# Cross-attention: next scores between the second and third turning, inverse of the sums on ScalarE, VectorE's product behind its copies

### What does this kernel compute?

```python
x = x + jnp.tanh(g_xattn[0]) * _L0_xattn_ref(...)   # linear attention
x = x + jnp.tanh(g_ffn[0]) * _L0_ffn_ref(...)       # experts
x = x + jnp.tanh(g_xattn[1]) * _L1_xattn_ref(...)   # the part changed here
x = x + jnp.tanh(g_ffn[1]) * _L1_ffn_ref(...)       # two local layers

def _L1_xattn_ref(x_query, x_context, Wq, Wkv, Wp, bp, ln_g, ln_b):
    # 8 sequences of 256 queries and 256 keys, 16 heads of 16
    q = layernorm(heads(x_query @ Wq), ln_g, ln_b) * 4
    k = layernorm(heads(k_part(x_context @ Wkv)), ln_g, ln_b)
    attn = jax.nn.softmax(jnp.einsum('bhqd,bhkd->bhqk', q, k), axis=-1)
    out = jnp.einsum('bhqk,bhkd->bqhd', attn, v)
    return out @ Wp + bp
```

### What does the change do?

The scores of the next step are issued after two turnings instead of three. The inverse of the sums is no longer a reciprocal on VectorE but a logarithm and an exponential on ScalarE, after that tick's exponentials. VectorE's product follows its copies of heads 0 and 1 instead of standing before them. The counter of that work has three counts per chunk instead of two.

```diff
-        pv_ready, o_done = count("pv_ready", 1), count("o_done", 2 * C)
+        pv_ready, o_done = count("pv_ready", 1), count("o_done", 3 * C)
...
# TensorE, tick(p)
                         if is_step(g + p - 1):
-                            for j in range(3):
+                            for j in range(2):
                                 turn_probs(g + p - 1, j)
                         if is_step(g + p):
                             scores(g + p)
                         if is_step(g + p - 1):
-                            turn_probs(g + p - 1, 3)
+                            for j in range(2, N):
+                                turn_probs(g + p - 1, j)
...
# ScalarE
+                def invert_sums(g):
+
+                    unit, c = g // Q, g % Q // 2
+                    act.wait_ge(pv_ready.sem, pv_ready.at(g, 1))
+                    act.wait_ge(o_done.sem, o_done.at(unit, 3 * c))
+                    nc.scalar.activation(rec[:], ps_o[:, S:2 * S], ACT.Ln).then_inc(o_done.sem, 1)
+                    act.wait_ge(o_done.sem, o_done.at(unit, 3 * c + 1))
+                    nc.scalar.activation(rec[:], rec[:], ACT.Exp, scale=-1.0).then_inc(o_done.sem, 1)
...
                         if is_step(g + p):
                             for j in range(1, N):
                                 exps(g + p, j)
+                        if p == 0 and is_step(g - 1):
+                            invert_sums(g - 1)
+                        if p == 2 and is_step(g + 1):
+                            invert_sums(g + 1)
...
# VectorE
                 def finish_chunk(g):
 
                     unit, c = g // Q, g % Q // 2
-                    dve.wait_ge(pv_ready.sem, pv_ready.at(g, 1))
-                    nc.vector.reciprocal(rec[:], ps_o[:, S:2 * S]).then_inc(o_done.sem, 1)
-                    dve.wait_ge(o_done.sem, o_done.at(unit, 2 * c + 1))
+                    dve.wait_ge(o_done.sem, o_done.at(unit, 3 * c + 2))
...
                             peaks(g + p)
-                        if p == 0 and is_step(g - 1):
-                            finish_chunk(g - 1)
                         if p == 1 and is_unit(i - 1):
                             add_output(i - 1)
                         if p == 2:
                             if is_unit(i + 1):
                                 copy_heads(i + 1, 0)
-                            if is_step(g + 1):
-                                finish_chunk(g + 1)
                         if p == 3 and is_unit(i + 2):
                             average_x(i + 2)
                         if is_step(g + p):
                             copy_first(g + p)
+                        if p == 0 and is_step(g - 1):
+                            finish_chunk(g - 1)
+                        if p == 2 and is_step(g + 1):
+                            finish_chunk(g + 1)
```

More of the change, by code:

```diff
@@ L973, in values @@
                     if not odd:
-                        pe.wait_ge(o_done.sem, o_done.at(unit, 2 * c))
+                        pe.wait_ge(o_done.sem, o_done.at(unit, 3 * c))
                     pe.wait_ge(first_copied.sem, first_copied.at(g, 2))
@@ L1024, in output @@
                 def output(unit):
-                    pe.wait_ge(o_done.sem, o_done.at(unit, 2 * C))
+                    pe.wait_ge(o_done.sem, o_done.at(unit, 3 * C))
                     pe.wait_ge(q_scaled.sem, q_scaled.at(min(unit + 2, B - 1), 1))
```

### What did one profiled run look like?

The page is one execution under the profiler, slowest core; times in us unless marked ns, Lnnn a source line. Parts: engine busy times, 40 slices in busy tenths (PEclk is TensorE's granted clock), DMA queues, the critical chain, the costliest instruction groups (busy, mean ns, idle before and its releaser), DMA issues.

```text
span 1411.0 us, 22687 instructions
## 1 busy us (share of the span) xinstructions
PE 1265.0 (90%) x7618; PEld 891.8 (63%) x7618; DVE 648.8 (46%) x1518; ACT 670.9 (48%) x1741; POOL 360.6 (26%) x394
## 2 busy tenths in 40 slices
PE   7996889999468888886789999999999999999987
PEld 3554778888445665654356766676766667666665
DVE  1223511011048777874455455555455454554432
ACT  3332344343235666553345555555555555554532
POOL 2000400000222223101444344333344333432310
PEclk9998999999769999999889999999999999999999
DMA  4020649999500000000000000001001000000000
GB/s 163 15 100 27 231 154 331 314 331 312 185 16 9 9 9 9 2 1 1 17 1 1 1 1 1 1 1 46 1 16 41 21 1 9 9 8 8 1 8 23
DMA packets 57807, 85.84 MB, mean 61 GB/s; under 512 B 7484, under 2 KB 45712, under 8 KB 57712
## 3 DMA queue, kind: packets, MB, share of 16 engines
q1 hardware_dynamic: 55072, 77.40, 16.4%
q0 software_dynamic: 2640, 7.21, 1.4%
HBM read 74.38 MB, written 10.22 MB: 60 GB/s over the span
## 4 chain that ended last, share of the span: by engine, by line
PE 38%; issue 9%; POOL 3%; ACT 1%; DVE 1%; POOLq 0%; ACTq 0%; DVEq 0%; PEldq 0%
PE l_bank L1492 8%; PE l_bank L1552 8%; PE l_bank L1562 6%; PE l_bank L1513 3%; PE l_ps_o L1473 3%; PE l_ps_s L1446 3%; PE l_ps_t L1460 2%; PE l_ps_t L1505 2%; POOL l_R L1832 1%; POOL l_prob L1823 1%; PE l_bank L1537 1%; PE l_bank L1531 1%; ACT l_prob L1683 0%; POOL l_R L1845 0%; ACT l_probT L1690 0%
## 5 line engine op out<-in xcount | busy, mean ns | idle before, releaser
L1823 POOL TENSOR_TENSOR l_prob<-l_prob,l_rsum 128x768 f32<-128x768 f32 x64 | 94.1, 1471 | 411.7 <-DVE l_rsum L1909 411.7
L1492 PE MATMUL l_bank<-wqkv,l_hT 128*128 128x512 f32 x384 | 191.9, 627 | 3.8 <-ACT l_hT L1670 3.8
L1552 PE MATMUL l_bank<-l_centred,w 128*128 128x256 f32 (+1 forms) x704 | 161.1, 382 | 1.4 <-ACT l_centred L1736 1.4
L1683 ACT ACTIVATE l_prob<-l_prob,l_peak 128x128 f32<-128x128 f32 (+1 forms) x256 | 114.1, 448 | 74.1 <-DVE l_peak L1902 73.9
L1552 PEld LDWEIGHTS l_bank<-l_centred,w 128*128 128x128 f32 (+1 forms) x704 | 129.0, 188 | 21.2 <-issue 4.5
L1902 DVE CUSTOM_DVE_ANT_0 l_prob<-l_ps_s,l_mask 128x128 f32<-128x128 f32 (+1 forms) x256 | 75.9, 352 | 97.7 <-PE l_ps_s L1446 97.7
L1492 PEld LDWEIGHTS l_bank<-wqkv,l_hT 128*128 128x128 f32 x384 | 69.3, 196 | 72.5 <-issue 71.7
L1087 ACT ACTIVATE h_prob<-h_ps_s,h_peak 128x256 f32<-128x256 f32 x256 | 98.8, 495 | 2.6 <-DVE h_peak L1170 2.6
L967 PE MATMUL h_ps_t<-const,h_prob 128*128 128x128 f32 x512 | 76.1, 282 | 23.1 <-DVE h_probT L1177 20.0
L1562 PE MATMUL l_bank<-l_hid,w 128*128 128x256 f32 (+1 forms) x384 | 95.5, 393 | 0.7 <-DVE l_hid L1956 0.7
L1956 DVE SCALAR_TENSOR_TENSOR l_hid<-l_bank,cols,l_gelu 128x256 f32<-128x256 f32 x96 | 46.3, 482 | 103.3 <-ACT l_gelu L1744 103.3
(11 more groups left out here) (202 smaller groups left out, 2152.1 us busy)
## 6 DMA issues: line engine op xcount, KB each, us to landing
m_w<-W SPq DMA_DIRECT2D x46, 1024.0 KB, 7.7
wqkv<-F_wqkv SPq DMA_DIRECT2D x2, 1536.0 KB, 6.9
sorted_x<-a_zeros SPq DMA_DIRECT2D x1, 2944.0 KB, 12.0
m_b<-b SPq DMA_DIRECT2D x23, 128.0 KB, 8.8
m_xr<-sorted_x SPq DMA_DIRECT2D x23, 128.0 KB, 5.8
sorted_y<-m_y POOLq DMA_DIRECT2D x23, 128.0 KB, 6.3
w<-F_w SPq DMA_DIRECT2D x2, 1386.0 KB, 8.9
a_ctx<-ctxT SPq DMA_DIRECT2D x4, 512.0 KB, 4.5
```

Of the source, the lines that this page charges most:

```text
L1492: mm = nc.tensor.matmul(ps("qkv"[n] + str(t), unit)[:], hT[:, c, t * P:(t + 1) * P], wqkv[:, c, n * INNER:(n + 1) * INNER], start=(c == 0) ...
L1552: mm = nc.tensor.matmul(to[0:m, n * S:(n + 1) * S], w1[:, c, start:start + m], centred[:, c, :], start=(c == 0), stop=(c == C - 1))
L1683: op = nc.scalar.activation(part, part, ACT.Exp, scale=-1.0, bias=peak[g % 2][:, e, w:w + 1], accum_out=sums[g % 2][:, e, w:w + 1])
L1823: nc.gpsimd.tensor_tensor(blocks, blocks, spread(rsum[g % 2][:, :, 1:4], P, 3), ALU.mult).then_inc(prob_done.sem, 1)
```

### What were the times without the change?

| what | before |
|---|---|
| median of 3 runs | 1410.35 us (1405.43 to 1411.65) |
| the profiled execution | 1412.79 us, span 1411.0 us |
| cross-attention | about 402 to 660 us of the span |
| in it, TensorE matmuls busy | 216.2 of 258.0 us |
| in it, VectorE / ScalarE busy | 192.3 / 152.1 us |
| in it, mean granted TensorE clock | 0.97 |
| one middle unit, scores to scores | 496.86 to 528.25 us |
| its four ticks begin at | 496.86, 505.50, 513.78, 521.79 us |
| peaks, 128 of them | 79.4 us, 683 ns each |
| exponentials, 256 of them | 98.8 us, 495 ns each |
| turning of probabilities, 512 matmuls | 76.1 us, TensorE idle 23.1 us before them, 20.0 of it for VectorE's copy |
| inverse of the sums, 16 of them | 1758 ns each; the product after it 424 ns |

### What was predicted before the run?

Cross-attention was taken as bound by TensorE, with waits on VectorE or ScalarE each step. Gains of 1.05, 0.55 and 0.75 less 0.55 made 1.8 us a unit, 14 in eight, plus 1.5: about 15 us, so 1395 us, range 1384 to 1406.

### Did it help?

Change in run time: -0.91%.

The changed kernel took 1396.43 us (median of 4 runs, 1395.79 to 1401.74), the kernel before 1411.0 us in the same session (4 runs, 1405.43 to 1411.74). The ratio is 0.9909, with a 95% interval of 0.9885 to 0.9933: 14.6 us faster.

A forecast was written before the change was run, and what follows sets the result against it.

The forecast's parts named there:

- First tick: First step of a cross-attention unit: turning plus gap no longer stand ahead of the scores, 1.05 us gained.
- Third tick: Third step of a unit: the 1.23 us wait for VectorE's inverse goes, less VectorE's other work, 0.75 us gained.
- Fourth tick: Fourth step of a unit: third turning delays ScalarE's copies and exponentials after the scores, 0.55 us lost.
- ScalarE's two passes: Between ScalarE's last exponential and next copy: about 0.39 us each, nearly free because ScalarE idles there.
- Second tick: Second step of a unit: 0.55 us gained; VectorE's sum of squares comes 0.42 us later, covered by TensorE's output product.
- The last unit: Last of eight cross-attention units: 1.8 us gained like each unit, plus 1.5 us as no projection hides the inverse.
- The rival: Exponentials pace all 32 steps: each pays 0.56 us, only eight third turns return 1.23 us; 1418 us; slower given 0.06.

### Why was the prediction right in its time and wrong in its parts?

The kernel became 14.6 us faster (1411.0 to 1396.43 us, ratio 0.9909, 0.9885 to 0.9933), and 1395 was predicted. The main cause is that TensorE no longer waits for VectorE's copies between its second and third turning (transposing) of probabilities: the idle time ahead of the turnings fell from 23.1 to 0.4 us, and with it went two falls of TensorE's clock in the last of the eight units. Some of these 22.7 us came back as waits elsewhere, 6.4 us ahead of the output products and 4.3 us ahead of the turnings of heads; cross-attention as a whole became 15.0 us shorter. The change does this twice over. With the inverse moved to ScalarE alone the kernel was 9.4 us faster than before; with the scores moved alone, 8.8 us; together 14.6. The first takes most of the wait away, the second fills it with scores, so they share part of the gain.

Point by point, for a middle unit with its four ticks (steps of four heads):

- First tick, 1.05 us to be gained because turning and gap no longer stand ahead of the scores: right. From the turning of normalised rows to the next scores the time went from 6.32 to 5.25 us, 1.07 less.
- Third tick, 0.75 us to be gained as the inverse leaves the path: right, 0.79 (8.01 to 7.22 us).
- Fourth tick, 0.55 us to be lost because the third turning now lies between the scores and ScalarE's copies and exponentials: right. From its scores to the next unit's turning of normalised rows it went from 8.78 to 9.25 us, 0.47 more.
- ScalarE's two passes at 0.39 us each, nearly free in its pause: right, 0.43 and 0.42 us. Of the 16 products that use them, the trace shows only the last one waiting for them.
- Second tick, 0.55 us to be gained: wrong, this step failed. The prediction had VectorE's product delay the sum of squares of the next unit's heads by 0.42 us, and said that TensorE's output product covers this. The tick became 0.60 us longer. The output product can't cover that chain, as it is at its end: it waits for VectorE to scale the next unit's heads out of the PSUM bank that it will write. ScalarE's deviation feeds the scaling, and stands behind ScalarE's copy of head 2, which now waits for a turning behind the scores; this wait the prediction left out. With the scores moved alone the tick was as long (8.88 us). With the deviation put ahead of that copy in the changed kernel, the output product's wait fell from 1.49 to 1.16 us and a middle unit from 30.60 to 30.27. With VectorE's product put behind the sum of squares, so that the delay of 0.42 us is gone, nothing moved (30.60, wait 1.49). That delay costs something only where the copy of head 2 does not hold the chain: with the inverse moved alone the tick was 0.25 us longer than before.
- The last unit, 1.8 us and 1.5 more to be gained: far too small, it gained 8.14 us. The 1.5 stood for one exposed inverse. There were two, each with a wait of 2.00 us (0.44 and 1.23 us in a middle unit), since no next unit's work fills either chunk. Behind each the granted clock fell to its lower level and the scores took 2.09 us for 1.15, about 1.6 us a fall by the rows. The inverse at the very end is on the path as well: the output product's wait there went from 2.33 to 1.40 us.

So a middle unit gained 0.79 us (1.07 + 0.79 - 0.47 - 0.60) where 1.8 was said, and the last one 8.1 where 3.3 was said. The two misses cancelled, and that the time came so close to 1395 us is luck. The range held the time, but the account behind it was right only in three of four ticks of a middle unit. The rival, exponentials that pace every step so that each pays 0.56 us, did not come true: ticks got longer only where ScalarE's list fed something with no slack, in the second tick and across the fourth.

That the falls of the clock cost 3 of the last unit's 8 us is read from the durations on both levels; no run kept the waits and held the clock. Each part alone shortened the waits (the inverse to 0.44 us, the scores to 0.92 us) and saw no fall. The first unit gained 1.90 us. Its third and fourth ticks gained 2.23 (14.46 to 12.23 us), as they did in both further kernels that have the two parts. Its first two ticks are not settled: they start at half clock in both kernels (granted clock 0.50) and took 16.80 to 18.98 us over the six traces, 16.80 and 18.60 in two kernels that differ only in the order of ScalarE's list.

### What carries over to other kernels?

When two edits attack one wait, price the wait once, and try each edit alone: here each brought over half of the whole. Read the last pass of a pipelined loop by itself, as what hides a wait in the middle is missing there: here waits of 0.44 and 1.23 us became 2.00 us each, with a slower clock besides. When an instruction is moved to a later place in one engine's list, follow every instruction behind it in the lists that it feeds, to the next user of the same PSUM bank, before saying that something covers it.

### What did the runs show of the hardware?

TensorE's granted clock fell right behind each of two waits of 2.00 us in the last unit of the kernel before, in stretches in which it also had shorter waits (4.58 of 6 us busy around the first). It did not fall after waits of 1.49 us in middle units, nor in the four ticks of the last unit when the longest wait there was 0.92 us, nor right behind a wait of 2.33 us ahead of the last output product of the kernel before (clock 1.00 from 657 to 663 us). So the length of one wait does not decide it, and what does stays open here. The Trainium skill, "TensorE: Matmul & The Clock Gate", section "What's actually happening", says that the gate passes 1.2 or 2.4 GHz by how busy the array has recently been; the trace agrees as to the two levels, with 2.09 us for the scores behind the wait of 2.00 us against 1.15 us elsewhere.

ScalarE's logarithm and exponential over 256 columns take 0.85 us together, half of VectorE's 1.76 us for the inverse of as many sums, even apart from the question which engine has time for it.
